# Hyperbolic sums gathered four nodes a row straight to their nodes, and three reworked stages of a four-layer graph network

### What does this kernel compute?

```python
edge_index = jnp.stack([src, dst])
h = jnp.maximum(_layernorm(x, axis=-1), 0.0)
x = x + _L0_gnn_ref(h, edge_attr_64, ...)             # softmax over the edges of a node
h = jnp.maximum(_layernorm(x, axis=-1), 0.0)
x = x + _L1_gnn_ref(h, edge_index, 12500, W, b)       # mean of the neighbours, then a linear layer
h = jnp.maximum(_layernorm(x, axis=-1), 0.0)
x = x + _L2_gnn_ref(h, W, c, edge_index)              # hyperbolic attention
h = jnp.maximum(_layernorm(x, axis=-1), 0.0)
x = x + _L3_gnn_ref(h, src, dst, edge_type_8, ...)    # relational attention, 8 relations, 4 heads

# L2, its dense start (a table of the nodes), its sums over edges, its dense end
p = jnp.tanh(fn) * f / fn                             # f: the rows, clipped to a norm of 0.98
Mp = p @ W
t = Mp * arctanh(clip(sqrt_c * pn, -0.9, 0.9)) / pn / sqrt_c     # then clipped
hh = jnp.tanh(sqrt_c * tn) / sqrt_c / tn * t
# per edge: a distance e of hh[row] and hh[col]; ex = exp(e)
att_log_h = segment_sum(ex * log_h[col], row) / segment_sum(ex, row)
z = jax.nn.elu(att_log_h) + EPS                       # then clipped
h_prime = jnp.tanh(sqrt_c * zn) * z / sqrt_c / zn

# L3, its dense start: what the edges gather by relation
feat_all = jnp.einsum('ni,rhid->rnhd', x, conv_weights)
el_all = jnp.einsum('rnhd,rhd->rnh', feat_all, attn_l)
er_all = jnp.einsum('rnhd,rhd->rnh', feat_all, attn_r)
```

### Which lines change?

1. `hyperbolic_edges`: the edge weights lie in PSUM, in one buffer instead of two in SBUF.
2. `finish_mean`: the table is made in pieces of 40, 40 and 20 rows instead of twice 50. The first is done ahead of the last fifth, and the arctanh that all rows shared is taken within each piece. The second product has PSUM banks of its own, and ScalarE's program is in another order.
3. `finish_hyperbolic`: GpSimd gathers four rows of `run_g` per index straight to four neighbouring rows of each partition, 25 gathers in all; the list in DRAM, the 8 stores to it and the 8 loads from it are gone. The indices are written in `finish_softmax` by one store of 4-byte elements and loaded at the start of the hyperbolic edges. The quarters are 20, 24, 28 and 28 rows. The elu of the next quarter is begun within this one, `bn_stats` takes the place of squares and sums, and the transposes and their copies are done four rows at a time.

```diff
...
-        final_g = dram("final_g", (BLOCK_PIECES, BLOCKS), I32)
+        final_g = dram("final_g", (BLOCKS * P // TOGETHER,), I32)
         run_g = dram("run_g", ((NT + 1) * P, ACC2), F32)
-        acc_g = dram("acc_g", (BLOCKS * P, ACC2), F32)
...
+        sums_at = dest[0:NP, :, :].rearrange("p g k -> p (g k)")[:, 0:NB // TOGETHER]
...
-                weight = buf("weight", [P, 2, BT])
...
+                weight = psum("ps_weight", [P, W])[:, 0:BT]
...
-                            slot_free(act, messaged, c)
+                            slot_free(act, messaged, c, ago=1)
...
+        AT_QUARTERS = (0, 20, 44, 72, NB)
+
         def quarter(q):
-            return slice(q * (NB // QUARTERS), (q + 1) * (NB // QUARTERS))
+            return slice(AT_QUARTERS[q], AT_QUARTERS[q + 1])
...
-                    self.ps_t, self.ps_y = banks_of.ps_t[0:K, :, :], banks_of.ps_y
+                    self.ps_t = banks_of.ps_t[0:K, :, :]
...
+                self.ps_y = ctx.enter_context(nc.psum_tensor(f"{name}_ps_y", [NP, 2, 2 if self.wide else 1, 512], F32))
...
+                        for k in range(GROUP):
+                            mm = nc.tensor.transpose(self.ps_t[:, g % 2, k * NP:(k + 1) * NP], rows[:, (g * GROUP + k) % ring, :],
...
+                        if self.wide:
+                            for k in range(GROUP):
+                                b = h * GROUP + k
+                                if b >= 2:
+                                    pe.wait_ge(self.taken, b - 1)
                                 for half in range(2):
...
+                                mm.then_inc(self.multiplied, 1)
...
-                halves = [slice(h * NB // 2, (h + 1) * NB // 2) for h in range(2)]
+                thirds = (fifths(0, 2), fifths(2, 4), fifths(4, 5))
+                FIRST = 4
+
+                def ordinal(q):
+                    return q + (q >= FIRST)
+                at_third = (FIRST, FIFTHS + 1, FIFTHS + 2)
...
-                                    pe.wait_ge(lin2.taken, (q - 1) * EACH)
...
-                                pe.wait_ge(lin1.taken, min(q + 1, FIFTHS) * EACH)
...
                         for q in range(FIFTHS):
-                            at, here, more, first = fifth(q), fifth(q % TURNS), q + 1 < FIFTHS, (q - 1) * EACH
+                            at, here, more, first, k = fifth(q), fifth(q % TURNS), q + 1 < FIFTHS, (q - 1) * EACH, ordinal(q)
+                            if q == FIRST:
+                                spread_out(0)
+                                lin1.act(act, (q + 1) * EACH - 1, (q + 1) * EACH)
...
+                            roots(2 * k + 1, nf[:, at])
+                            tanhs(k + 1, th[:, at], nf[:, at])
+                            if q:
+                                project(first + 4, first + EACH, first)
+                            square(2 * q + 2, T[:, at, :], G[:, here, 0:D])
+                            if q:
                                 keep(first + EACH - 1, first + EACH)
-                            roots(2 * q + 1, nf[:, at])
                             if more:
                                 lin1.act(act, (q + 1) * EACH, (q + 1) * EACH + 2)
-                            tanhs(q + 1, th[:, at], nf[:, at])
+                            roots(2 * k + 2, np_[:, at])
...
+                                lin1.act(act, (q + 1) * EACH + 2, (q + 2) * EACH - (q + 1 == FIRST))
...
-                        logarithms(act, ask_log, logged, 1, s)
-                        project((FIFTHS - 1) * EACH, FIFTHS * EACH, (FIFTHS - 1) * EACH)
-                        keep(FIFTHS * EACH - 1, FIFTHS * EACH)
...
+                        spread_out(1)
+                        spread_out(2)
...
+                        def table_of(h):
+                            at, k = thirds[h], at_third[h]
...
+                            step(v.tensor_scalar(t1, np_[:, at], sc_, None, ALU.mult))
+                            atanh_over(dve, step, ask_log, logged, 2 * h + 1, t1, np_[:, at], s, k_, at)
+                            step(v.tensor_scalar(by_k[:, here], k_, isc_, None, ALU.mult))
+                            dve.wait_ge(lin2.taken, at.stop // GROUP)
+                            step(v.tensor_tensor(q, q, bcs(by_k[:, here], at), ALU.mult))
...
+                        for q in range(FIFTHS):
+                            at, here, k = fifth(q), fifth(q % TURNS), ordinal(q)
+                            if q == FIRST:
+                                table_of(0)
...
+                        table_of(1)
+                        table_of(2)
...
-                        by_block = acc_g.rearrange("(b j n) f -> b j (n f)", b=BLOCKS, j=BLOCK_PIECES)
-                        for j in range(BLOCK_PIECES):
-                            sp.wait_ge(got_sums[j], 16)
-                            for some in (slice(0, BLOCKS - BLOCKS % 16), slice(BLOCKS - BLOCKS % 16, BLOCKS)):
-                                sp.dma_start(by_block[some, j, :], sums_b[some, j, :]).then_inc(kept, 16)
-                        sp.wait_ge(kept, 32 * BLOCK_PIECES)
-                        for q in range(QUARTERS):
-                            for some in (slice(0, EVEN), slice(EVEN, NP)):
-                                sp.dma_start(acc[some, quarter(q), :], nodes(acc_g[0:N, :])[some, quarter(q), :]).then_inc(got_acc[q], 16)
...
+                        for q in range(QUARTERS):
+                            for b in range(AT_QUARTERS[q], AT_QUARTERS[q + 1], TOGETHER):
+                                pool.indirect_dma_start(out=acc[:, b:b + TOGETHER, :].rearrange("p n f -> p (n f)"), out_offset=None,
+                                                        in_=run_g.rearrange("(t n) f -> t (n f)", n=TOGETHER),
+                                                        in_offset=bass.IndirectOffsetOnAxis(
+                                                            ap=sums_at[:, b // TOGETHER:b // TOGETHER + 1], axis=0)).then_inc(got_acc[q], 16)
...
+                        chain = {0: power, 7: length, 10: bend, 18: deviation}
...
+                        def take_group(q, h):
+                            for g in range(h * GROUP, (h + 1) * GROUP):
+                                if q + 1 < QUARTERS and g - AT_QUARTERS[q] in chain:
+                                    chain[g - AT_QUARTERS[q]](q + 1)
+                                take(g)
...
+                            first, end = AT_QUARTERS[q] // GROUP, AT_QUARTERS[q + 1] // GROUP
...
-                                if g > q * EACH:
...
-                            take((q + 1) * EACH - 1)
+                                if g > first:
+                                    take_group(q, g - 1)
+                            take_group(q, end - 1)
...
+                        def elu_parts(q):
+                            at = quarter(q)
+                            n, A = at.stop - at.start, acc[:, at, 1:ACC2]
+                            by_den = factors[:, 0, 0:n]
+                            dve.wait_ge(got_acc[q], 16 * (n // TOGETHER))
+                            step(v.tensor_scalar(den[:, at], acc[:, at, 0], 1e-16, None, ALU.add))
+                            step(v.reciprocal(by_den, den[:, at]))
+                            step(v.scalar_tensor_tensor(T[:, at, :], A, 0.0, bcs(by_den, at), ALU.min, ALU.mult))
+                            dve.sem_inc(ask_exp, 1)
+                            step(v.scalar_tensor_tensor(Hn[:, at, :], A, 0.0, bcs(by_den, at), ALU.max, ALU.mult))
...
+                        elu_parts(0)
...
                             dve.wait_ge(exped, q + 1)
-                            step(v.scalar_tensor_tensor(z, t, -1.0, z, ALU.add, ALU.add))
-                            step(v.tensor_scalar(z, z, EPS2, None, ALU.add))
-                            norms(dve, step, z, n1, ask_root, root, q + 1, at)
+                            step(v.scalar_tensor_tensor(z, T[:, at, :], -1.0, z, ALU.add, ALU.add))
+                            mean_e, mean_o, m2_e, m2_o = moments(z, n)
...
                             clip_norm(step, n1, clip_c_, f1, t1)
                             step(v.tensor_scalar(t1, n1, sc_, None, ALU.mult))
                             dve.sem_inc(ask_tanh, 1)
                             step(v.reciprocal(f2, t1))
                             step(v.tensor_tensor(f1, f1, f2, ALU.mult))
+                            if q + 1 < QUARTERS:
+                                elu_parts(q + 1)
                             dve.wait_ge(tanhed, q + 1)
-                            step(v.tensor_tensor(f1, f1, th[:, at], ALU.mult))
...
+                            step(v.tensor_tensor(by_f, f1, th[:, at], ALU.mult))
+                            for b in range(0, n, ADDED):
+                                m = min(ADDED, n - b)
...
+                                step(v.scalar_tensor_tensor(some, z[:, b:b + m, :], EPS2, by_f[:, b:b + m, None].broadcast_to([NP, m, D]),
```

(105 more changed lines are left out.)

173 lines of the change are left out of this document (70 added, 103 removed).

### What does the profiler show before the change?

How to read it: one execution, slowest core, us unless ns; L and a number is a source line. 1 busy time by engine, 2 the same in 40 slices (tenths; PEclk the granted TensorE clock), 3 DMA queues, 4 the chain that set the end, 5 groups by cost and what they waited for, 6 DMA issues and landing times. The chain is left out here.

```text
span 9704.7 us, 123076 instructions
## 1 busy us (share of the span) xinstructions
PE 6038.8 (62%) x28151; PEld 5344.9 (55%) x28151; DVE 6984.2 (72%) x14899; ACT 4948.8 (51%) x10374; POOL 7010.8 (72%) x7381
## 2 busy tenths in 40 slices
PE   3555555554155666665488888888856666666561
PEld 3555555542155555554478888888854544544451
DVE  7877777778466666653567777777764888888884
ACT  5666666652066666664356666666645333333331
POOL 5777777764777777776677777777746777777775
PEclk8777777775588888887555555555558776777765
DMA  6554545541522222222175555555545444444442
GB/s 145 132 134 131 132 132 133 132 121 37 177 66 64 67 67 66 67 66 50 45 109 106 106 106 106 105 106 105 106 107 156 132 133 136 132 133 134 135 132 83
DMA packets 1463014, 1051.23 MB, mean 108 GB/s; under 512 B 1014877, under 2 KB 1180246, under 8 KB 1461545
## 3 DMA queue, kind: packets, MB, share of 16 engines
q0 software_dynamic: 235520, 312.13, 17.3%
q1 hardware_dynamic: 829502, 371.00, 15.7%
q10 hardware_dynamic: 397557, 363.20, 11.6%
HBM read 574.49 MB, written 470.98 MB: 108 GB/s over the span
## 5 line engine op out<-in xcount | busy, mean ns | idle before, releaser
L1246 POOL DMA_INDIRECT h_rows_d<-table,h_idx_d x1840 | 1762.3, 958 | 568.8 <-issue 559.8
L624 POOL DMA_INDIRECT rows<-table,idx_all x1664 | 1571.1, 944 | 572.2 <-issue 506.7
L624 POOL DMA_INDIRECT rows<-table3s,idx_all x1664 | 1571.0, 944 | 518.1 <-issue 506.7
L1023 POOL DMA_INDIRECT m_rows<-table,idx_all x1664 | 1572.2, 945 | 507.0 <-issue 506.7
L1053 PE MATMUL m_ps_sort<-m_hot_high,m_hot_low 128*128 128x224 f32 x3328 | 928.4, 450 | 621.6 <-DVE m_hot_high L1147 544.6
L1053 PEld LDWEIGHTS m_ps_sort<-m_hot_high,m_hot_low 128*128 128x128 f32 x3328 | 816.0, 251 | 705.1 <-DVE m_hot_high L1147 577.9
L803 PE MATMUL ps_score<-ident,rows 128*128 128x128 f32 x1664 | 534.1, 423 | 846.4 <-DMA rows<-table,idx_all 716.7
L878 ACT ACTIVATE ex<-ex 128x512 f32<-128x512 f32 x416 | 262.0, 630 | 1550.8 <-DVE ps_ex L690 1550.8
L1266 PE MATMUL h_ps_sum<-h_rows_d,h_hot 128*128 128x65 f32 x3680 | 821.1, 413 | 315.1 <-DVE h_rows_d L1403 315.0
L1266 PEld LDWEIGHTS h_ps_sum<-h_rows_d,h_hot 128*128 128x128 f32 x3680 | 785.0, 324 | 399.4 <-issue 399.4
L803 PEld LDWEIGHTS ps_score<-ident,rows 128*128 128x128 f32 x1664 | 427.8, 315 | 881.4 <-issue 881.4
(11 more groups left out here) (455 smaller groups left out, 15129.3 us busy)
## 6 DMA issues: line engine op xcount, KB each, us to landing
scan<-out_e ACTq DMA_DIRECT2D x832, 256.0 KB, 3.8
h_near<-table SPq DMA_DIRECT2D x1840, 32.5 KB
run_g<-h_run ACTq DMA_DIRECT2D x230, 260.0 KB
part_b<-part SPq DMA_DIRECT2D x832, 64.0 KB
max_b<-top ACTq DMA_DIRECT2D x416, 128.0 KB, 2.9
scan<-m_out_e SPq DMA_DIRECT2D x416, 128.0 KB
attr<-in_edge_attr SPq DMA_DIRECT2D x415, 128.0 KB
h_rows_d<-table,h_idx_d POOLq DMA_INDIRECT x1840
```

The source lines that it names most:

```text
L624: pool.indirect_dma_start(out=rows[:, b, k, h * GW:(h + 1) * GW], out_offset=None, in_=table3s.rearrange("n (q f) -> (n q) f", f=HEADS) if ...
L1023: pool.indirect_dma_start(out=rows[:, b, k, h * D:(h + 1) * D], out_offset=None, in_=table1, in_offset=bass.IndirectOffsetOnAxis(ap=idx_al ...
L1246: pool.indirect_dma_start(out=rows_d[:, b, k, :], out_offset=None, in_=table2, in_offset=bass.IndirectOffsetOnAxis(ap=idx_d[:, c * BT + k: ...
```

### How fast was the old version?

| | before |
|---|---|
| time, median of 3 runs | 9688.66 us |
| profiled execution, its own time | 9706.45 us |
| its span in the profile | 9704.7 us |
| TensorE clock granted, mean | 0.67 |
| busy: DVE, POOL, PE, ACT | 6984.2, 7010.8, 6038.8, 4948.8 us |
| gathers of the hyperbolic edges (L1246, POOL, 1840): busy; idle before them; of that by issue | 1762.3; 568.8; 559.8 us |

### What was predicted before the run?

The prediction took two dense stages that no other work overlaps to set the gain, with the hyperbolic edges between them bound by GpSimd's gathers. Its terms, 10 + 3 + 22 + 9 = 44 us, gave 9645 us, between 9625 and 9667.

### Faster or slower?

Change in run time: -0.65%.

The kernel after takes 9626.05 us, the median of 4 runs (9621.53 to 9627.95), beside 9689.03 us (9687.66 to 9690.14) for the kernel before on the same chip: 63 us less, a ratio of 0.9935 with a 95% interval of 0.992 to 0.995. The kernel before took another time in each of the three series in which it was measured, 9689, 9707 and 9722 us (the last two on two different chips), and its profile of 9706.45 us is not from the series of 9689. So the two profiles lie 85 us apart where the timed runs lie 63 apart; their stages say where time went, not to the microsecond how much.

What follows compares the result with a forecast made beforehand.

Steps and rivals of the forecast that it cites:

- weights in PSUM change nothing there: Hyperbolic edges between the dense stages: bound by GpSimd's gathers, idle time nearly all issue, so moving the weights gains nothing.
- 10 us for the list: Start of the hyperbolic layer's dense end: without the list VectorE starts its first quarter at 7224 instead of 7234.
- the smaller first quarter: Hyperbolic dense end: quarter 0, 20 rows instead of 25 plus part of quarter 1, takes about 26 us instead of 28.
- 22 of the 35 us: Hyperbolic dense end: 100 scatters take 161 us, 126 back to back; early elu and growing quarters save 22 of the waits.
- forecast at 9 us: Mean's dense part: VectorE ends about 10 us earlier; GpSimd's scatters stop any gain at about 15; 9 us counted.
- 30 saved in five fifths: Mean's dense part: each fifth loses most of two waits, about 30 us in five.
- 20 spent on arctanh by pieces: Mean's dense part: three pieces with an arctanh each cost about 20 us more than two.
- The two waits that were to go: Mean's dense part: waits of 4.2 and 2.5 us in each fifth, most of which was to go.
- The strongest way to a slower kernel: Mean's part loses 20 us to extra arctanh and ScalarE's order, scatters stay held, only the list's 13 us won: 9696 us.

### Why it became faster, and where the forecast was right and wrong

The main cause is one that the forecast had written off. It said that the hyperbolic edges are bound by GpSimd's gathers, with hardly any idle time but issue, and that weights in PSUM change nothing there. The first half holds, the second does not follow. With the weights alone moved to PSUM the kernel before went from 9707.3 to 9677.9 us; with the weights alone moved back to SBUF the kernel after, on another chip, went from 9645.6 to 9674.6 us. That is 29 us both times, the largest of the steps that were measured, of a whole that was 63 us in one series and 76 in another. While VectorE multiplied 520 elements a partition with both operands in SBUF, the gather that GpSimd began beside it took 1.06 us in the mean instead of 0.94: it was held until the multiplication was over. That befell one gather in eight, 221 of 1840, and makes up 25 us in the trace of the kernel before. With one operand in PSUM no gather beside the multiplication is held (0.943 us in the mean), and the mean of all falls from 958 to 944 ns. The step that failed is the inference from "no idle time to win" to "nothing to win": what bounds a stage can become shorter itself. The trace of before showed it, in one gather of eight.

The Trainium skill states the rule, on the page SBUF — State Buffer, section Who interferes with whom: a VectorE instruction with two inputs in SBUF contends with a GpSimd instruction that reads SBUF, and one with at most one does not, outside VectorE's 2-port modes. The traces agree, with indirect gathers, whose indices lie in SBUF, as the instruction that is held: 1.06 us beside two inputs in SBUF, 0.94 beside one.

The start of the hyperbolic layer's dense end was forecast at 10 us for the list and 2 to 3 for the smaller first quarter. VectorE started it 21 us earlier, not 10, because the forecast left the weights' landing where it was, 21 us after the stage's first load; it came at 11. With the direct gathers alone the weights landed at 11 us and the kernel took 18.7 us less. The second term came to nothing: the first quarter took 28.1 us before and 27.6 after, since it now begins the next quarter too, and TensorE lost 1 us waiting for GpSimd's memset.

The 100 scatters behind it were forecast to lose 22 of the 35 us by which they were longer than back to back, and all 35 were read as waits for VectorE. They lost 17.4 from first start to last, and about half of the reading was wrong: the kernel before spent 114.7 us in these scatters where 100 at the median of 0.97 us make 97, so some 18 of the 35 us were scatters that took longer, and not waits. After the change the scatters were 15 us shorter and the waits behind the first product only 2. With the factors and products of VectorE's multiplications back in SBUF the scatters were as long as before, 1146 ns in the mean instead of 998, but from first to last they took only 3 to 4 us more (147.8 us against 144.6 and 143.9), because the waits shrank in exchange. So some 3 to 4 of the 17 us come from scatters that are no longer held. The rest is left for VectorE's and ScalarE's quicker turns, as forecast; no run tried these alone, but with the direct gathers alone the scatters still took 159.3 us.

The mean's dense stage was forecast at 9 us: 30 saved in five fifths, 20 spent on arctanh by pieces. Measured in the two profiles, the stretch from the first gather to the end of the fourth fifth took 21 us less, the part behind it 14 more, and VectorE ended 7 us earlier. The two waits that were to go were 4.2 and 2.5 us in the fourth fifth but 1.4 together in the first, 26 us in all five, and a third wait grew from 0.3 to 1.7. The whole stage won 13.7 us there and 8 to 14 over all runs, because the next stage also starts sooner behind VectorE's end, after 12 us instead of 18. The forecast had not counted that. It goes with a last stored piece of 20 rows instead of 50 ahead of the lists' loads; that the size of the piece is the reason was not tried alone.

So 44 us were forecast and 63 measured, 1 us inside the stated range. That the range held is in part luck: the largest step was put at nothing, the list's term was half of what it brought, the smaller first quarter's came to nothing, and the scatters' was too large. The strongest way to a slower kernel, ScalarE's new order costing the mean's stage 20 us, did not come about.

What stays open is why the whole differs by series: the kernel before varies between 9689 and 9722 us, the gain between 63 and 76, and the single steps add up to 80 to 86 (29 for the weights, 19 for the gathers, 8 to 14 for the mean's stage, 24 for the rest of the dense end by its stretches of 254.4 and 230 us). In the series of the 63 no single step was run. For the weights the traces give a part of the answer. In the profile of the kernel after from that series the multiplication ends 0.18 us (median) after the gather beside it begins, in the profile of the same kernel from the series of the 76 it ends 0.24 us after. If each such gather were held for this overlap less 0.126 us, as it is with the weights in SBUF, that would be 14 us in the first and 26 in the second, by estimate from these rows; 27 were measured in the second. That is most of the 13 us between the two gains. It is an estimate and not shown, since no profile of the kernel before comes from the series of the 63, and why the overlap differs stays open.

### What carries over to other kernels?

Where GpSimd's indirect transfers bound a stage, look at single ones beside VectorE's instructions and not at idle time alone: a mean of 958 ns with a median of 945 was the whole clue. Put one operand of VectorE's repeated two-input operations in PSUM if a bank is free; here 8 floats a partition were worth 29 us. Off the bound the same cure is worth little: 15 us of shorter scatters were 4 to 6 us of time.

### What did the runs show of the hardware that was not expected?

A held gather does not slow down in proportion, it waits: with the weights in SBUF its extra time was the overlap with the multiplication less 0.12 to 0.13 us, in the kernel before in all 207 gathers that overlapped by more than 0.15 us, in the kernel after with its weights put back in all 211. And the operand's place costs VectorE next to nothing: the same multiplication took 690 ns with the weights in SBUF and 685 with them in PSUM.

The same kernel before took 9689, 9707 and 9722 us in three series, in each within 7 us, the last two on two different chips. A profile of 9706 us read beside times of 9689 makes the change look 22 us larger than the runs of one series do.
